# A graph network on one core: both attention layers over edge lists instead of dense masks, with the lists made in the counting front and ScalarE making two of four heads' weighted one-hots

**Trace summary.** One profiled execution on the slowest core, in us unless ns is written; L12 is line 12 of the kernel. 1 busy time (PEld: TensorE's weight loads), 2 busy tenths in 40 slices (PEclk: granted clock), 3 DMA queues, 4 the chain that ended last, 5 costly groups with the idle time before them and its releaser, 6 DMA issues. The chain is left out here.

```text
span 1781.4 us, 27924 instructions
## 1 busy us (share of the span) xinstructions
PE 1589.1 (89%) x10121; PEld 1403.0 (79%) x10121; DVE 1240.1 (70%) x1980; ACT 580.8 (33%) x876; POOL 98.2 (6%) x58
## 2 busy tenths in 40 slices
PE   4999788978878799799979997959999989999996
PEld 4675354545548799799979997957999989999996
DVE  7346766656418999998999899943664275656774
ACT  2332122323312443354335434423222232224522
POOL 1000000000013001300310040000000000000000
PEclk8999899999988899999989998978999999999998
DMA  8674043245466655566366654426776646645652
GB/s 210 230 244 146 10 95 80 81 90 114 87 187 178 194 177 195 178 207 229 97 195 189 208 174 143 130 79 198 221 236 212 229 163 212 212 169 197 209 205 79
DMA packets 175693, 297.80 MB, mean 167 GB/s; under 512 B 35787, under 2 KB 118093, under 8 KB 175061
## 3 DMA queue, kind: packets, MB, share of 16 engines
q1 hardware_dynamic: 175476, 296.04, 54.3%
q10 hardware_dynamic: 96, 0.12, 0.0%
HBM read 227.41 MB, written 68.70 MB: 166 GB/s over the span
## 5 line engine op out<-in xcount | busy, mean ns | idle before, releaser
L1091 PE MATMUL ah_ps<-ah_xr,ah_T 125*125 125x194 f32 x2400 | 406.4, 333 | 41.2 <-issue 37.8
L1091 PEld LDWEIGHTS ah_ps<-ah_xr,ah_T 125*125 125x125 f32 x2400 | 403.0, 191 | 43.6 <-issue 38.6
L1666 PE MATMUL sl_ps<-sl_masks,sl_wH 125*125 125x256 f32 x1800 | 322.8, 282 | 10.6 <-DVE sl_wL L1506 9.6
L1666 PEld LDWEIGHTS sl_ps<-sl_masks,sl_wH 125*125 125x125 f32 x1800 | 275.6, 187 | 12.6 <-DVE sl_wL L1506 6.4
L923 ACT ACTIVATE ah_T<-ah_T,ah_kq 125x625 f32<-125x625 f32 x240 | 195.9, 817 | 223.6 <-DVE ah_T L1021 223.6
L1666 PE MATMUL sl_ps<-sl_masks,sl_wL 125*125 125x256 f32 x900 | 253.7, 282 | 0.0
L1004 DVE CUSTOM_DVE_ANT_0 ah_dump<-ah_krow,ah_gap 125x1250 bf16<-125x1250 f32 x120 | 206.1, 1781 | 14.5 <-DMA ah_krow<-ah_d_k 14.4
L1021 DVE SCALAR_TENSOR_TENSOR ah_T<-ah_rows,ah_k_rest 125x625 f32<-125x625 f32 x240 | 211.0, 881 | 0.4
L1028 DVE SCALAR_TENSOR_TENSOR ah_T<-ah_T,ah_cnt 125x625 f32<-125x625 f32 x240 | 192.4, 802 | 19.1 <-DMA ah_cnt<-d_C 17.4
L1666 PEld LDWEIGHTS sl_ps<-sl_masks,sl_wL 125*125 125x125 f32 x900 | 168.5, 187 | 0.0
L612 PE MATMUL fr_ps<-fr_col_hot,fr_row_hot 125*128 x516 | 119.0, 364 | 42.7 <-DVE fr_col_hot L406 38.1
(11 more groups left out here) (189 smaller groups left out, 2057.5 us busy)
## 6 DMA issues: line engine op xcount, KB each, us to landing
sl_masks<-sl_d_xr SPq DMA_DIRECT2D x60, 768.0 KB, 4.3
ah_gap<-d_gap SPq DMA_DIRECT2D x120, 312.5 KB, 3.6
ah_cnt<-d_C SPq DMA_DIRECT2D x240, 156.2 KB, 3.8
sl_d_xr<-sl_xs SPq DMA_DIRECT2D x60, 384.0 KB, 4.1
ah_rows<-ah_d_rows SPq DMA_DIRECT2D x24, 625.0 KB, 5.2
fr_raw<-in_w SPq DMA_DIRECT2D x36, 384.0 KB, 5.9
d_gap<-fr_gap SPq DMA_DIRECT2D x30, 312.5 KB, 2.5
d_C<-fr_C SPq DMA_DIRECT2D x15, 625.0 KB, 10.7
```

The costliest lines, as they stand in the source:

```text
L1091: mm = pe.matmul(o, T[:, g % TR, t * P:(t + 1) * P], xr[:, r, j], start=(first and t % 2 == 0), stop=final, skip_group_check=True)
L1666: mm = pe.matmul(flat[:, u * TW:(u + 1) * TW], a[:, i % AR, ts], xr[:, i % LR, x, fs], start=(first and u % 2 == 0 and q == 0), stop=(last ...
```

**Starting point.**

- median of the runs: 1785.6 us
- profiled execution, its own time: 1783.22 us
- its span: 1781.4 us
- mean granted TensorE clock: 0.941
- PE busy: 1589.1 us (89%)
- DVE busy: 1240.1 us (70%)
- ACT busy: 580.8 us (33%)
- POOL busy: 98.2 us (6%)
- DMA: 297.80 MB, 167 GB/s on average

**Task.**

```
x   = layernorm(x + gcn(x @ W0) + b0)           # edges and self loops, weights 1/sqrt(deg deg)
def rgat(x, W, q, k, heads):                    # W: 3 x 768 x 768
    xr    = einsum('nd,rdf->rnf', x, W)         # every node under every relation
    oi, oj = xr[etype, dst], xr[etype, src]
    alpha = leaky_relu(oi @ q + oj @ k, 0.2)    # one per edge and head
    e     = exp(alpha - segment_max(alpha, dst)[dst])
    a     = e / (segment_sum(e, dst)[dst] + 1e-16)
    return segment_sum(a * oj, dst) + bias
h   = elu(rgat(x, W1, q1, k1, heads=4))         # 4 heads of 192 columns
out = layernorm(x + rgat(h, W2, q2, k2, heads=1))
```

**Patch.** Every edge gets a place in a list in which the edges of each tile of 125 destinations are padded to pairs of chunks of 128: 88 pairs, 176 chunks, 44 quads of four chunks. `front` makes, beside the counts, five tables from it: `edge_row` (the row of the transformed nodes that an edge reads), `slot_dst` (its destination inside the tile), `rel_hot`, `empty` (padding) and `pair_tile` (the tile of a pair). It does so by a prefix sum on DVE and a matmul of one-hots on PE (`list_hots`, `list_part`). The high and low parts of x1 (`xH`, `xL`) stay on chip between the stages instead of `xT`, `d_C` is no longer written, and w0 takes a way through memory (`d_w0`) ahead of x in SP's queue. One function, `relation_layer`, replaces both layers.

In it the transformation of all nodes under all relations is stored to memory for both layers (60 units of 384 columns). The maxima stay dense, from `d_gap`. Then, in place of strips: POOL gathers the rows of a chunk's 128 sources by an indirect DMA; PE fetches for each edge its destination's terms from a table by a one-hot (`pick`); DVE adds, takes the maximum of both slopes, ACT the exponential; a one-hot of destinations is multiplied by the weights; PE multiplies it with the gathered rows, two chunks into one PSUM result; DVE adds that to the tile's accumulator, whose address is read from a register. In the first layer the plain one-hot is made once, DVE multiplies it for heads 0 and 1 and ACT for heads 2 and 3 (eight scaled copies a quad). The second layer has the one-hot and its weight in one instruction.

The core of the diff:

```
+NPAIR = (E + NT * (2 * CH - 1)) // (2 * CH)
+NCH = 2 * NPAIR
+NQ = NCH // 4
+QR = 4
...
+            def list_part(b):
+                pe.wait_ge(lo_made, b + 1)
+                for c in range(b * LB, (b + 1) * LB):
+                    pe.wait_ge(hi_made, 2 * (c + 1))
+                    mm = pe.matmul(ps[:, 6, 0:2 * NCH], lo_hot[:, b % LR, c % LB],
+                                   hi_val[:, c % (LR * LB)].rearrange("p a n -> p (a n)"), start=(c == 0), stop=(c == ET - 1))
+                mm.then_inc(list_used, 1)
...
+def relation_layer(kit, keep, lists, name, H, xH, xL, w, wqk, bias, d_gap, d_dl, residual, out):
...
+        @block.gpsimd
...
+            for c in range(NCH):
+                if c >= 4 * QR and c % 2 == 0:
+                    pool.wait_ge(pair_done, (c - 4 * QR) // 2 + 1)
+                pool.indirect_dma_start(rows(c // 4)[:, c % 4], None, d_xr,
+                                        bass.IndirectOffsetOnAxis(ap=edge_row[:, c:c + 1], axis=0)).then_inc(gathered[c // 4 % QR], 16)
...
+        @block.scalar
...
+            for q in range(NQ):
+                act.wait_ge(alpha_made, q + 1)
+                act.activation(ex[:, 4 * q:4 * q + 4], al[:, q % 2, 0], ACT.Exp).then_inc(exped, 1)
+                if first:
+                    act.wait_ge(exped, q + 1)
+                    act.wait_ge(plain_made, q + 1)
+                    if q >= 2:
+                        act.wait_ge(pair_done, 2 * (q - 1))
+                    for c in range(4):
+                        for h in range(HD, H):
+                            ins = act.activation(hot[:, q % 2, c, h], plain[:, q % 2, c], ACT.Copy, scale=ex[:, 4 * q + c, h:h + 1])
+                    ins.then_inc(hot_made_act, 1)
...
+        @block.vector
...
+            for q in range(NQ + 2):
+                if q < NQ:
+                    g = piece_before(q)
+                    if g is not None:
+                        hot_rows(g)
+                    alpha(q)
+                if 1 <= q <= NQ:
+                    weighted_hot(q - 1)
+                    if first and q < NQ:
+                        plain_hot(q)
+                if q >= 2:
+                    p = 2 * (q - 2)
+                    if p % 8 == 0:
+                        ts = kit.tiles_of(pair_tile, p, 8, DVE)
+                    for i in range(2):
+                        add_pair(p + i, ts[(p + i) % 8])
+                if q < NQ and q % 2 and piece_before(q - 1) is not None:
+                    take_picked(piece_before(q - 1))
...
+            def alpha(q):
+                v.wait_ge(rqe_made, q // 2 + 1)
+                v.wait_ge(gathered[q % QR], 64 * (q // QR + 1))
...
+            def add_pair(p, t):
+                v.wait_ge(pair_done, p + 1)
...
+                a = acc[:, bass.ds(t, 1)].rearrange("p o a d -> p (o a) d")
+                v.tensor_tensor(a, a, ps[0:P, 2 * (p % PR):2 * (p % PR) + 2, 0:SW], ALU.add).then_inc(added, 1)
...
+        @block.tensor
...
+            def pair(p):
+                q = p // 2
+                if p == 0:
+                    pe.wait_ge(xs_made, 2 * NU)
+                if p >= PR:
+                    pe.wait_ge(added, p - PR + 1)
+                if p % 2 == 0:
+                    pe.wait_ge(hot_made, q + 1)
+                    if first:
+                        pe.wait_ge(hot_made_act, q + 1)
+                for c in (2 * p, 2 * p + 1):
+                    r = rows(q)[:, c % 4]
+                    for a in range(2):
+                        o = ps[0:P, 2 * (p % PR) + a]
+                        if first:
+                            for s in range(HH):
+                                mm = pe.matmul(o[:, s * (W + 2):(s + 1) * (W + 2)], hot[:, q % 2, c % 4, a * HH + s], ...)
+                        else:
+                            mm = pe.matmul(o[:, 0:SW], hot[:, q % 2, c % 4, 0], r[:, a * SW:(a + 1) * SW], ...)
+                mm.then_inc(pair_done, 1)
```

More of the change, by code:

```diff
@@ L46 @@
 GROUPS = [(0, 500), (500, 500), (1000, 250)]
-HALF = N // 2
-HT = HALF // P
-ZC = FH + 2
+NPAIR = (E + NT * (2 * CH - 1)) // (2 * CH)
+NCH = 2 * NPAIR
+NQ = NCH // 4
+QR = 4
+PIECE = 8
+PW = PIECE * CH
+NPIECE = NCH // PIECE
+WHY = "a pair's tile is counted from the ends of nine tiles where the table is made"
 class Kit:
@@ L1184, in second_layer @@
[L1184 to L1190 removed]
+        dst_row_in = [S(f"dst_row_in{i}") for i in range(2)]
@@ L1304, in _ @@
+            if first:
+                for c in range(FC):
+                    weights(1, c)
             sp.dma_start(brow[:], bias.rearrange("(o n) -> o n", o=1).to_broadcast([P, D])).then_inc(brow_in, 16)
+            for g in range(0 if first else 2):
+                load_dst(g)
             for k, (b, j) in enumerate(units):
-                q = k - FIRST_MAX + GR
-                if GR <= q < U:
-                    gaps(q)
+                if first:
+                    for q in ([k // 2 + GR] if k % 2 == 0 else []):
+                        if q < U:
+                            gaps(q)
+                    if 1 <= b < NB - 1 and j < FC:
+                        weights(b + 1, j)
+                else:
+                    q = k - FIRST_MAX + GR
+                    if GR <= q < U:
+                        gaps(q)
+                    if j < FC and b + 1 < NB:
+                        weights(b + 1, j)
+                    g = k - PICK_AT + 1
+                    if 2 <= g < EARLY:
+                        load_dst(g)
@@ L1596, in _ @@
-            for t in range(HT, NT):
-                take(t)
-                variance(t)
-                if t > HT:
-                    scale_and_shift(t - 1)
-            scale_and_shift(NT - 1)
+            if first:
+                for q in range(U):
+                    for h in range(H):
+                        masked_max(q, h)
+                make_rows()
+            else:
+                for c in range(FC):
+                    weight_low(0, c)
+                for k, (b, j) in enumerate(units):
+                    if j >= NT - FC and b + 1 < NB:
+                        weight_low(b + 1, j - (NT - FC))
+                    if FIRST_MAX <= k < FIRST_MAX + U:
+                        masked_max(k - FIRST_MAX, 0)
+                    if k == PICK_AT - 1:
+                        make_rows()
+                    g = k - PICK_AT
+                    if 0 <= g < EARLY:
+                        hot_rows(g)
+                    if 1 <= g <= EARLY:
+                        take_picked(g - 1)
@@ new lines, in _ @@
+            v.wait_ge(added, NPAIR)
+            v.tensor_scalar(zr[:], acc_seg[:, :, K0:NSEG, W], Z_EPS, None, ALU.add).then_inc(zr_made, 1)
+            v.wait_ge(zr_made, 1)
+            link(v.reciprocal(zr[:], zr[:]))
+            if first:
+                for t in range(NT + 2):
+                    if t < NT:
+                        take(t)
+                    if 1 <= t <= NT:
+                        elu(t - 1)
+                    if t >= 2:
+                        low(t - 2)
+            else:
+                v.wait_ge(pre_made, NT)
+                for t in range(NT):
+                    take(t)
+                    variance(t)
+                    if t:
+                        scale_and_shift(t - 1)
+                scale_and_shift(NT - 1)
@@ new lines, in turn @@
+            def turn(t):
+                b = 2 * (t % 2)
+                pe.wait_ge(elu_made, t + 1)
+                if t == 0:
+                    pe.wait_ge(added, NPAIR)
+                if t >= 2:
+                    pe.wait_ge(hl_made, t - 1)
+                for c in range(FC):
+                    tr = pe.transpose(ps[:, b + c // 3, (c % 3) * P:(c % 3 + 1) * P], v_sb[:, t % VR, 0, c * CH:(c + 1) * CH],
+                                      ident[0:P, 0:P])
+                tr.then_inc(turned, 1)
```

1576 lines of the change are left out of this document (682 added, 894 removed).

**Forecast.** The prediction took dense passes over all pairs of nodes, on PE and in the heads also DVE, as the bound. Front 583, first layer 572 and second 541 make 1696, with 1.8 outside the span 1700 us; range 1590 to 1870.

**After the run.** Change in run time: -8.8%.

The changed kernel took 1630.9 us (median of 4 runs, 1625.6 to 1632.3) against 1787.6 before on the same chip: a ratio of 0.912, with a 95% interval of 0.908 to 0.915. The forecast was 1700, within 1590 to 1870. The direction and the range held; the gain came out at 8.8%, not 4.7%.

What follows compares the result with a forecast made beforehand.

Steps and rivals of the forecast that it cites:

- first term: Front: copying w0 in memory ahead of the loads of x takes 17 us, x turned at 50 instead of 33.4.
- The second: Front: about eight degree one-hots, 17 us, lie after the last turn of x; degrees done at 68 instead of 42.8.
- The third: Front's PE-bound stretch: 160 more matmuls of 352 columns, 26 us, and some 4 for a lost h0 bank: +30.
- The fourth, +21 for the windows: Front's window phase: 34 us of w2 sums come back with 10 passes making A; between 0 and 41, taken as 21.
- stall of the stores: First layer's units: PE waits some 19 us while loads queue ahead of the first store; 0 at 335 GB/s.
- the ranges named as signs: Edge loops: 6 to 7 us a quad in the first layer, 5.3 to 6 in the second, if the forecast is right.
- The sign named for the forecast: Edge loops: a POOL queue that sits in its waits for a finished pair, if the forecast is right.
- rival 1: Both loops: POOL's issue sets the pace; gain gone at 1.77 us per gather, 1867 at 2.0; chance 0.18.
- the fourth: Rival: more is hidden, no store stall, loops at PE's 5.9 and 5.2, half the front's additions: 1595; chance 0.18.
- rival 3: Both loops: memory sets the pace with scattered 3.1 KB rows; at 243 GB/s 1785, no change; chance 0.12.
- rival 5: Loops: the granted clock may fall with gaps in every quad; at 0.72, 1841; chance 0.06 together with rival 2.
- rival 2: Both loops: gathers go one after the other at 4.2 us, 16.8 a quad, 2640; chance 0.02.

Runs made afterwards that it cites:

- early-degrees run: Changed kernel with 16-bit window table, TensorE counting degrees after the first six tiles of x instead of all ten: 1607.3 us, ratio 0.903.
- short-sums run: Changed kernel with 16-bit window table, the 36 sums of w2 run over 8 columns instead of 768: 1628.5 us, ratio 0.914.
- one-hots first: Changed kernel with 16-bit window table, VectorE making a quad's weighted one-hots before waiting for the next quad's gathered rows: 1615.8 us, ratio 0.907.
- the run with the extra addition: Changed kernel with 16-bit window table, one more VectorE addition of 776 elements a quad from PSUM in the first layer's loop: 1642.2 us, ratio 0.922.
- four-head run: Changed kernel with 16-bit window table, all four heads' weighted one-hots multiplied on VectorE, none on ScalarE: 1669.9 us, ratio 0.935.
- control: Changed kernel with only its window table kept in 16-bit numbers and two counters moved by a constant: 1629.8 us, ratio 0.914.
- two-gather run: Changed kernel with 16-bit window table, each chunk of 128 rows gathered by two indirect DMAs of 64 rows: 2016.6 us.
- half-length rows: Changed kernel with 16-bit window table, TensorE multiplying only even chunks, and each gathered row 1552 bytes instead of 3104: 1608.2 us.

**Why the prediction was right, and where it was too small.**

The mechanism was right: the dense passes over all pairs went, the front grew, and both layers shrank by more. The sum was 67 us too long, and all three stages share in it.

- **The front: 583 predicted, 565.6 measured**, 58.7 us more than before, just under the 60 named as a sign. Its first term put x turned at 50 for the copy; it was 39, since before the change w0 stood ahead of the last tiles of x too. The second, 17 us of one-hots behind the last turn, came as told (39.4 to 59.3), and the early-degrees run shows that it is on the path. The third, +30 in the PE-bound stretch, was +31.5 (152.5 against 121.0). The fourth, +21 for the windows, was +10.5, and the sums, its main part, give none of it that the short-sums run can see. What those 10.5 us are was not tried. The trace has two things to say. PE is busy 290 us there and not 282, with nearly the same count of instructions, at a granted clock of 0.89 and not 0.91. And beside POOL's new passes for the low half of x1 some of VectorE's column one-hots become slow, 2.23 us for two in the row below and not 0.86; but these are 6 of 258, 7 us in all, and the short-sums run, with only 2 of them, was no faster.

```profile
351.38 2.23 DVE L553 TENSOR_SCALAR fr_col_hot<-fr_io_col,fr_win_off,fr_col_key 125x750 f16 x2
...
351.64 1.75 POOL L400 TENSOR_TENSOR xL<-fr_wT,xH 128x750 fp32r<-128x750 f32 x1 [30.10 <-ACT xH L702]
```

- **The first layer's units: 226 and 4 for the barrier predicted, 216.4 measured.** The stall of the stores is there, at the place named, with 9.7 us of PE's waiting and not 19. Two sums were off: 13, 191 and 19 are 223, and 10.2 MB at 335 GB/s are 30 us, which leaves about 11 of the 19 and not 0. The queue ran faster than the 270 GB/s taken:

```profile
582.70:604.90 22.20, 22.20 (x130) 21.91 (x130) 16.25 (x23) 2.82 (x9) 0.00 (x0) 1.00 0.97 363
```

- **The loops: this is the step that failed in size.** "Four resources between 5.2 and 5.9 on two-deep buffers do not overlap perfectly; I take 6.5 a quad", and 5.7 in the second layer. They overlap: 5.74 and 5.23, PE at 99%, and both loops ran under the ranges named as signs. 0.76 and 0.47 us over 44 quads are 33 and 21 us, the largest part of the miss. PE's own price was near (5.9 and 5.2); the surcharge was not. A small one is there: with the one-hots first the same work of PE ran at 5.63 and 5.13, so some 0.1 us a quad of the changed kernel's pace is the order of VectorE's waits, although PE counts as busy. That it is not 0.6 is in part because VectorE was not level with PE: 4.8 us busy and not 5.9. Where it was brought level, in the run with the extra addition, a surcharge of 0.33 us showed, half of the 0.6 taken. The 0.9 us of the four-head run are another thing: there POOL itself became the longest.
- **The start of the loops was under-sized**, 14 and 9 us predicted, 25.3 and 19.6 measured, which hid 22 us of that miss. The text had the cause (a late gather holds `alpha`, and behind it the weights), but priced one quad's gathers and not two. The one-hots-first run takes 7 of the 22 away from the first pair's start (21 and 14 us against the control's 24 and 19); the rest is open. That two misses offset each other here is luck.
- **POOL's gather, taken as 1.3 us in the middle between 0.49 and 2.10, is 1.25** alone, and 1.39 on average in the first loop with the hold-ups. No row of before showed it, so that the middle of two unlike prices came so near is luck too. It was the term with the widest bounds; the two-gather run, at some 2.4 us a chunk, lies on the slow side of its break-even of 1.77, as the formula has it. The sign named for the forecast did not show: POOL hardly sits in its waits for a pair (15.5 us in the first layer). It issues almost without a pause, the sign of rival 1, and still is not the bound, since PE is busy 99%.
- **VectorE's 5.9 was too high**: 182 of 220 us busy in the loop (830 to 1050) are 4.8. Some 0.5 of the 5.9 was for addresses and tile numbers, which the profile does not count as busy; most of the rest is that neighbouring passes overlap (their durations there add to 199 us, not 182). The price of the split, 26 us and only through VectorE, was wrong in kind as well: 40 us, of them some 28 through POOL by difference.
- **Of the rivals** the fourth came closest: the loops at PE's own pace, with half of the stall and a part of the front as in its 1595; its two signs, no idle PE at the stores and a front under 550, did not show. Memory (rival 3) moved 302 to 322 GB/s inside the loops, and the half-length rows show that it was not the limit at this pace; the clock (rival 5) stayed at 0.99 in the loops; the gathers do not follow one another (rival 2): one is issued every 1.25 to 1.39 us.
